# Sixteen shared-expert units moved to earlier steps of the loop

**Profile.** The page is one execution under the profiler, slowest core; times in us unless marked ns, Lnnn a source line. Parts: engine busy times, 40 slices in busy tenths (PEclk is TensorE's granted clock), DMA queues, the critical chain, the costliest instruction groups (busy, mean ns, idle before and its releaser), DMA issues.

```text
span 868.0 us, 37243 instructions
## 1 busy us (share of the span) xinstructions
PE 775.6 (89%) x15938; PEld 679.6 (78%) x15938; DVE 625.8 (72%) x1478; ACT 601.7 (69%) x1000; POOL 540.4 (62%) x958
## 2 busy tenths in 40 slices
PE   4899999999999999999999999999996676999960
PEld 3688888888888798889888888898885554899950
DVE  3767877788888987988898788778776665344424
ACT  3667677888888788878878887888784441466540
POOL 2345556666665787678767856875677463377770
PEclk9999999999999999999999999999999899899995
DMA  7594485621100000000000000000000011334328
GB/s 221 187 295 109 104 199 140 160 73 35 34 25 19 6 24 13 6 13 20 12 6 19 22 7 6 24 14 7 12 19 17 20 50 34 81 109 112 103 73 293
DMA packets 73907, 59.05 MB, mean 68 GB/s; under 512 B 5168, under 2 KB 66352, under 8 KB 73488
## 3 DMA queue, kind: packets, MB, share of 16 engines
q1 hardware_dynamic: 69200, 47.21, 20.0%
q0 software_dynamic: 4544, 9.45, 3.2%
HBM read 24.62 MB, written 29.92 MB: 63 GB/s over the span
## 4 chain that ended last, share of the span: by engine, by line
PE 64%; DVE 14%; ACT 12%; issue 5%; POOL 2%; DMA 2%; SPq 0%; POOLq 0%; DVEq 0%; ACTq 0%
PE ps L33 11%; PE ps L34 10%; PE ps L35 10%; PE ps L408 6%; PE ps L385 5%; PE ps L396 5%; PE ps L419 4%; PE ps L527 3%; PE ps L423 3%; PE ps L448 2%; DVE a_o_lo L796 2%; ACT a_prob L626 2%; ACT L645 2%; ACT L650 2%; POOL y_rows L1176 2%
## 5 line engine op out<-in xcount | busy, mean ns | idle before, releaser
L1095 POOL TENSOR_TENSOR a_prob<-a_prob,a_rtotal 128x512 f32<-128x512 f32 x128 | 134.1, 1068 | 88.3 <-DVE a_rtotal L792 87.6
L796 DVE TENSOR_TENSOR a_o_lo<-ps,a_o_hi 128x1024 f16<-128x1024 f32 x64 | 78.0, 1219 | 50.5 <-ACT a_o_hi L635 48.6
L616 ACT ACTIVATE a_qT<-ps 128x1024 f32<-128x1024 f32 x64 | 65.9, 1029 | 62.6 <-PE ps L35 62.3
L626 ACT ACTIVATE a_prob<-a_prob 128x512 f32<-128x512 f32 x128 | 75.8, 623 | 39.9 <-DVE a_prob L782 39.7
L1176 POOL DMA_INDIRECT y_rows<-a_pT,a_early x78 | 74.7, 958 | 44.1 <-ACT a_pT L681 22.5
L782 DVE TENSOR_TENSOR a_prob<-ps,a_top 128x512 f32<-128x512 f32 x128 | 82.4, 685 | 2.2
L779 DVE TENSOR_REDUCE a_top<-ps 128x16 f32<-128x1024 f32 x64 | 77.6, 1212 | 8.1 <-PE ps L385 8.1
L385 PEld LDWEIGHTS ps<-a_kT,a_qT 64*64 64x64 f32 x4096 | 73.7, 135 | 11.9 <-issue 7.7
L385 PE MATMUL ps<-a_kT,a_qT 64*64 64x64 f32 x4096 | 74.2, 218 | 6.5 <-issue 6.5
L635 ACT ACTIVATE a_o_hi<-ps 128x1024 f16<-128x1024 f32 x64 | 65.6, 1026 | 16.5 <-PE ps L408 16.2
L787 DVE TENSOR_REDUCE a_total<-a_prob 128x16 f32<-128x1024 f32 x64 | 76.9, 1201 | 0.0
(11 more groups left out here) (219 smaller groups left out, 2808.4 us busy)
## 6 DMA issues: line engine op xcount, KB each, us to landing
rows<-a_early SPq DMA_DIRECT2D x16, 1056.0 KB, 9.8
a_early<-rows SPq DMA_DIRECT2D x39, 132.0 KB, 2.3
a_early<-in_late SPq DMA_DIRECT2D x10, 256.0 KB, 5.2
c_all<-in_ctxT SPq DMA_DIRECT2D x1, 2048.0 KB, 12.5
x_gated<-in_x SPq DMA_DIRECT2D x4, 512.0 KB, 7.9
f_pay<-f_pay SPq DMA_DIRECT2D x32, 64.0 KB, 1.8
x_all<-y_rows SPq DMA_DIRECT2D x8, 256.0 KB, 5.0
c_all<-y_rows SPq DMA_DIRECT2D x8, 256.0 KB, 5.4
```

Of the source, the lines that this page charges most:

```text
L626: nc.scalar.activation(prob[:, n % 2, r], prob[:, n % 2, r], ACT.Exp, scale=SCALE).then_inc(exp_done, 1)
L796: nc.vector.tensor_tensor(o_lo[:].rearrange("p c b s -> p b c s"), pair[2].rearrange("p b (c s) -> p b c s", c=8), o_hi[:].rearrange("p c ...
L1095: nc.gpsimd.tensor_tensor(p, p, rtotal[:, r].unsqueeze(2).to_broadcast([P, 8, S]), ALU.mult).then_inc(prob_done, 1)
```

**Starting point.**

- time, median of 3 runs: 868.62 us (867.93 to 872.04)
- the profiled execution's own time, its span: 869.75 us, 868.0 us
- TensorE matmul busy: 775.6 us (89%)
- VectorE busy: 625.8 us (72%)
- ScalarE busy: 601.7 us (69%)
- GpSimd busy: 540.4 us (62%)
- chain that ended last: TensorE, VectorE, ScalarE: 64%, 14%, 12%

**Reference program.**

```python
def _expert(x, Wg, Wu, Wd):
    return jax.nn.silu(x @ Wg.T) * (x @ Wu.T) @ Wd.T
...
shared = _expert(x, Wg_s, Wu_s, Wd_s)             # every token
probs = jax.nn.sigmoid(jnp.einsum('bsh,eh->bse', x, Wr) + rb)
scores, idx = jax.lax.top_k(probs, TOP_K)         # 2 of 8 experts
cw = (jax.nn.one_hot(idx, E_ROUTED, dtype=x.dtype) * scores[..., None]).sum(-2)
out = shared
for e in range(E_ROUTED):
    out = out + cw[..., e:e + 1] * _expert(x, Wg[e], Wu[e], Wd[e])
...
x = x + jnp.tanh(g_ffn[0]) * _L0_ffn_ref(_layernorm(x, axis=-1), ...)
```

**Modification.** Every unit keeps its work and its order. Steps 65 to 75 take one or two units each, and the five units that stood at step 76, behind the last count, now stand at steps 72 to 75. Only unit 15 and one down product stand behind the last count at step 75; the down product of the last pair stays in the first block. Unit 4, the first with Silu, moves from step 70 to step 67.

```diff
-        UNITS = {66: (0,), 67: (1,), 68: (2,), 69: (3,), 70: (4,), 71: (5, 6), 72: (7,), 73: (8,), 74: (9,), 75: (10,), 76: range(11, 2 * NG)}
+        UNITS = {65: (0,), 66: (1, 2), 67: (3, 4), 68: (5,), 69: (6,), 70: (7, 8), 71: (9,), 72: (10, 11), 73: (12, 13), 74: (14,), 75: (15,)}
```

**Outcome.** Change in run time: +1.2%.

The changed kernel takes 878.14 us (median of 6 runs, 875.84 to 882.75) against 868.27 us (median of 6, 867.40 to 872.04): a ratio of 1.012, 95% interval 1.0091 to 1.0148, so 9.9 us by the medians. The profiled execution is the slowest of its six, 882.75 us, with a span of 881.0 us against 868.0; its trace therefore shows 13.0 us to account for.

A forecast was written before the change was run, and what follows sets the result against it. The last count plus an unchanged scatter was to bound the first load: 10.0 us of added TensorE work less 2 from the clock, count 8 us later, less 5.3 for the table, 2.7 more: 871.3 us, 8 in 10 between 866.5 and 876.5.

The forecast's parts named there:

- the wait of 5.3 us for the block table: SyncE queue before the first block's load: with every row landed it waits 5.3 us; the change takes this away.
- the eight scatters behind the count: Between last count and first load: the scatter stays unchanged, so every microsecond the count comes later is paid in full.
- the added 10.0 us of TensorE work: Ahead of the last count: units 10 to 14, 6.45 us, and two down products more, 3.56 us; little hidden.
- I take 2 us: TensorE clock: a denser TensorE should have fewer slow matmuls after waits, giving 2 us back.
- The slow matmul quoted for it: TensorE in the kernel before: matmuls following such waits are recorded at 0.63 us instead of 0.38.
- The rival named for the slow side: Silu between GELUs: three table loads, 3.8 us, no clock gain; count 13 us later, about 876 us; slower chance 0.38.
- the wait for a product made late in the same step: TensorE, two units a step: the second needs VectorE's late product; the unit at 708.13 already stood 1.67 us.

The follow-up runs named there:

- the changed kernel in the later series: The changed kernel run again without edit, beside the kernel with the first unit's product moved: 885.75 us, ratio 1.0133 to the kernel before.

**Why the prediction was wrong.**

It forecast 871.3 us, no change beyond half a per cent, in a range up to 876.5; measured were 878.14, 1.2% over the kernel before.

The main cause: a unit may only write its banks when VectorE's product of the unit two before has read them. With two units in one step that product is made in the same step, near its end, behind the tile's own work, and TensorE waits for it. In steps 66 to 68 the trace shows three such waits, 3.2, 4.1 and 3.2 us, and behind them the granted clock down to 0.50, its 1.2 GHz level. With nothing changed but that the first unit of each step has its activation and its product at the start of the next step, the kernel took 1.0027 times the time of the kernel before; without that, in the same series, 1.0133 times. Of the 10.5 us of waits, 1.2 were left. With one unit a step up to step 69 and the pairs in the steps behind, it took 1.0015 times.

Point by point:

- That the wait of 5.3 us for the block table falls away was right. In the changed kernel SyncE waits, before the first block, for the scattered rows alone, and from the count to the first block it is 16.6 us instead of 22.0.
- That the eight scatters behind the count are unchanged was right: from the first to the last of them 8.84 us, before 8.83.
- That little of the added 10.0 us of TensorE work is hidden came out in size: with the waits filled by matmuls that nobody reads, and the clock held at 1.00, the count came 10.3 us later than before. That these are the very microseconds of the added work is not shown; the trace shows waits and work mixed, and the waits alone are 10.5 us.
- The step that failed is the term "I take 2 us" back from the clock. Its sign was wrong: the clock cost some 5 us. The argument was that a denser TensorE has fewer slow matmuls; but the packing did not make it denser in time. The stretch from TensorE's turn of the normed tile in step 65 to that in step 69 went from 24.7 to 41.2 us, with longer waits in it than the 1.9 to 2.0 us of before. With the waits filled and the clock at its upper level the ratio to the kernel before fell from 1.012 to 1.0063, 5 us; in the traces the last count came 61.5 us behind the turn of step 65 instead of 70.9 in the changed kernel's slowest execution, 9.4 us. With 5 us of loss in place of 2 us of gain the sum is 10.3 for work and waits and 5 for the clock, less 5.4 for the table, some 10 us, where 9.9 were measured; that it meets so closely is partly luck, as each of the two ratios is uncertain by some 3 us.
- The reading behind that term was also wrong. The slow matmul quoted for it, 0.63 us at 700.45, follows a wait of 1.88 us for the normed tile, and the one behind the wait of 1.67 us for a product, at 708.13, took 0.38: the two rows did not show that waits for products bring slow matmuls.
- The rival named for the slow side, reloads of the activation tables, was given as about 876 us; its own terms, 10.0 and 3.8 less 5.3, give 8.5 us, 877.1. The three loads were there, but with units 4 and 5 through Tanh, which takes the loads out, the ratio stayed at 1.0120. Two of the three ran in the changed kernel while the chain that ended last went over VectorE and TensorE. With the products moved they are on that chain, two of them inside a wait of 5.1 us of TensorE at step 69; that kernel was not run without them.
- The prediction named the wait for a product made late in the same step and quoted one of 1.67 us from the kernel before, the unit at 708.13. But it priced the pairs by the length of the work moved, and not by the place in the step at which VectorE makes the product.

**What to carry to other kernels.**

An idle gap in a software pipeline takes more work only if what that work waits for is there in the gap, its inputs and also the buffers that it writes. Here it was the banks: find the engine that reads them last, and the place of that reading in the engine's program order, before counting the gap as room. When work is packed two to a step, the product that frees the banks belongs at the start of the next step, not behind that step's own chain; a third pair of banks would be another way and was not tried. And a wait of a few microseconds on TensorE should be priced together with what runs after it at the lower clock; here that was about half of the loss.

**What the runs showed of the hardware.**

The length of the packed steps varies from execution to execution. Three traces with the same units in steps 65 to 69 took 36.4, 39.0 and 41.2 us from the turn in step 65 to that in step 69 (with the packing kept only up to step 69, the changed kernel in the later series, and the changed kernel at first). Their three waits for products came to 9.0, 9.4 and 10.5 us; that the rest of the spread is the clock is not shown. With the waits of 3 to 4 us in the changed kernel the granted clock was down to 0.50, from 675 to 687 us; with 3.0 to 3.4 us of unread matmuls in each of those waits it stayed at 1.00 from 671 to 737 us. From one matmul of 512 columns to the next it was 0.43 us at the lower level and 0.22 at the upper. The Trainium skill, page "TensorE: Matmul & The Clock Gate", section "What's actually happening", says that the lower rate is the default and that activity releases it. The traces with the waits open and with the waits filled agree.

A table load took 1.28 us in every trace here, and the next activation started 1.29 us after the load had started (696.52 to 697.81 in the changed kernel). The Trainium skill, page "ScalarE: Activation LUTs", section "What ACT_TABLE_LOAD costs", has about 1283 ns for the load itself. The trace agrees.
